# First stage of an AdaLN, attention and FFN kernel computed by a seven-product scheme from batch 1 on

**Profile.** One profiled execution on the slowest core, in us unless ns is written; L12 is line 12 of the kernel. 1 busy time (PEld: TensorE's weight loads), 2 busy tenths in 40 slices (PEclk: granted clock), 3 DMA queues, 4 the chain that ended last, 5 costly groups with the idle time before them and its releaser, 6 DMA issues.

```text
span 1266.4 us, 18880 instructions
## 1 busy us (share of the span) xinstructions
PE 1234.0 (97%) x6960; PEld 1075.5 (85%) x6960; DVE 886.0 (70%) x1117; ACT 506.7 (40%) x823; POOL 462.5 (37%) x202
## 2 busy tenths in 40 slices
PE   7989999999999999999989999999999999999998
PEld 6868888888887888888868879999999999888886
DVE  3686775867768477777784569999888888544443
ACT  3443333242233144544453245555455555422220
POOL 3333333233348243343444443232222222544442
PEclk9999999999999999999999999999999999999999
DMA  8576455565644111111113243315232240342231
GB/s 283 187 236 217 165 199 199 178 209 198 233 174 167 54 54 64 50 50 66 50 50 117 100 166 134 134 67 200 76 126 113 89 152 16 109 159 97 99 99 66
DMA packets 50127, 164.72 MB, mean 130 GB/s; under 512 B 5392, under 2 KB 5520, under 8 KB 50064
## 3 DMA queue, kind: packets, MB, share of 16 engines
q1 hardware_dynamic: 41856, 133.96, 30.8%
q10 hardware_dynamic: 5712, 20.97, 4.2%
q0 software_dynamic: 2496, 8.91, 2.1%
HBM read 126.08 MB, written 37.75 MB: 129 GB/s over the span
## 4 chain that ended last, share of the span: by engine, by line
PE 84%; DVE 10%; issue 3%; ACT 2%; DMA 0%; ACTq 0%; SPq 0%; DVEq 0%; POOLq 0%; POOL 0%
PE psum L432 28%; PE psum L434 27%; PE psum L433 27%; PE psum L595 1%; DVE plain L1555 1%; DVE split L1784 1%; DVE split L1583 1%; DVE plain L1567 1%; ACT split L991 1%; DVE plain L1395 0%; DVE plain L1436 0%; DVE plain L1415 0%; DVE split L1400 0%; DMA plain<-wstream 0%; DVE small L1434 0%
## 5 line engine op out<-in xcount | busy, mean ns | idle before, releaser
L432 PE MATMUL psum<-split 128*128 128x512 f32 (+3 forms) x1936 | 660.5, 341 | 14.4 <-DVE plain L1415 4.8
L434 PE MATMUL psum<-split 128*128 128x512 f32 (+3 forms) x1936 | 649.6, 336 | 0.0
L433 PE MATMUL psum<-split 128*128 128x512 f32 (+3 forms) x1936 | 649.4, 335 | 0.0
L432 PEld LDWEIGHTS psum<-split 128*128 128x128 f32 x1936 | 368.5, 190 | 62.1 <-issue 10.6
L434 PEld LDWEIGHTS psum<-split 128*128 128x128 f32 x1936 | 368.3, 190 | 37.4
L433 PEld LDWEIGHTS psum<-split 128*128 128x128 f32 x1936 | 368.9, 191 | 33.1
L1239 POOL TENSOR_TENSOR split<-plain,split 128x1024 fp32r<-128x1024 f32 x60 | 148.2, 2479 | 109.6 <-ACT split L866 61.3
L1246 POOL TENSOR_TENSOR plain<-plain 128x1024 f32<-128x1024 f32 x32 | 109.2, 3411 | 214.2 <-ACT plain L887 206.7
L1354 POOL TENSOR_TENSOR split<-ffn_raw,split 128x1024 fp32r<-128x1024 f32 x30 | 76.0, 2534 | 233.8 <-ACT split L1140 233.8
L1822 DVE TENSOR_TENSOR m_parts<-plain,m_parts 128x512 fp32r<-128x512 f32 x32 | 68.6, 2150 | 84.6 <-ACT m_parts L1169 84.6
L1364 POOL TENSOR_TENSOR split<-down_raw,split 128x1024 fp32r<-128x1024 f32 x32 | 77.7, 2429 | 87.2 <-ACT split L1178 87.2
(11 more groups left out here) (135 smaller groups left out, 1290.1 us busy)
## 6 DMA issues: line engine op xcount, KB each, us to landing
plain<-wstream SPq DMA_DIRECT2D x60, 512.0 KB, 3.5
ffn_raw<-wstream SPq DMA_DIRECT2D x30, 1024.0 KB, 6.7
plain<-x_t SPq DMA_DIRECT2D x64, 256.0 KB, 2.7
plain<-x_rows SPq DMA_DIRECT2D x32, 512.0 KB, 5.2
out<-plain SPq DMA_DIRECT2D x32, 512.0 KB, 4.1
down_raw<-wstream SPq DMA_DIRECT2D x32, 512.0 KB, 3.4
y_middle<-plain ACTq DMA_DIRECT2D x16, 512.0 KB, 2.7
y_first<-plain ACTq DMA_DIRECT2D x8, 512.0 KB, 5.8
```

Of the source, the lines that this page charges most:

```text
L432: nc.tensor.matmul(out_ap, w_hl[0], x_hl[0], start=start, stop=False, skip_group_check=True)
L433: nc.tensor.matmul(out_ap, w_hl[0], x_hl[1], start=False, stop=False, skip_group_check=True)
L434: return nc.tensor.matmul(out_ap, w_hl[1], x_hl[0], start=False, stop=stop, skip_group_check=True)
```

**Starting point.**

| | before |
|---|---|
| median of 3 runs | 1269.71 us (1268.73 to 1269.83) |
| profiled execution, its own time | 1268.64 us |
| its span in the trace | 1266.4 us |
| TensorE, products | 1234.0 us busy (97%) |
| VectorE | 886.0 us (70%) |
| ScalarE | 506.7 us (40%) |
| GpSimd | 462.5 us (37%) |
| mean DMA rate | 130 GB/s |

**Computes.**

```python
# x (8, 512, 1024), cond (8, 512); b = batch
q_emb = relu(cond @ W3 + b3)
v_sum = sum(x, axis=1, keepdims=True)
y = relu(((512 * x + v_sum) * q_emb[:, None, :]) @ W2 + b2)      # first stage
scores = einsum('btd,d->bt', y, w_router)
# the 64 highest scores of each batch select rows of y: sel (512, 1024)
# h = rmsnorm(sel) -> q, k, v, rope, causal attention over all 512 rows,
# x1 = sel + attn @ wo; processed = x1 + (silu(h2 @ w_gate) * (h2 @ w_up)) @ w_down
# gated = sigmoid(score) * processed + (1 - sigmoid(score)) * sel
out = x + y.at[b, idx].set(gated)
```

**Patch.** For batches 1 to 7 the kernel takes two row tiles (a pair) at once and computes the pair's output by Strassen's scheme in Winograd's form: x of the pair is a 2 by 2 block matrix (row tile, half of the inner dimension), W2 is one too, and seven block products (each 4 inner chunks, 512 columns, 3 part products) replace eight. Four of the operands on the weight side are sums that are made once, in batch 0; four of the seven on the x side are sums made for each pair on VectorE, all seven split by ScalarE (high) and VectorE (low) into a ring of eight slots. Banks are shared by products where two sums need the same addend; ScalarE copies three bank contents to SBUF, VectorE adds the others. In batch 0 the bias is brought into PSUM by products of a one-row operand of ones with the bias row; later ScalarE writes it ("seed") into two banks ahead of each pair. Rectifiers and scores are done for both tiles of a pair. The addition of x is now made by the DMA: x is copied to the output in DRAM, and the store of y accumulates onto it. Part of the modulation of x goes from VectorE to ScalarE, with the sum times q_emb made ahead. The selection runs once for the first six batches and once for the last two, instead of four times for two. hT has another layout, and the wv loads and their parts follow the new buffers.

```diff
+PAIRS = 2 * (BATCH - 1)
+PRODUCTS = 7
+PARTS = PRODUCTS * PAIRS
+MEANS = 2 * (BATCH - 1)
+SEEDS = 2 * PAIRS
+SLOTS = 8
+FIRST_ORDER = (3, 0, 1, 2)
+GROUP_HOME = ((0, 1), (0, 1), (2, 0), (1, 2), (0, 1), (2, 0), (1, 2), (0, 1))
+EARLY = 6
+V_HOME = (0, 2, 3, 1)
...
+        W_B11, W_T1, W_T3, W_BT, W_T2 = (block_at(n, a) for n, a in (
+            ("w_b11", 32), ("w_t1", 76), ("w_t3", 92), ("w_b12_then_t4", 108), ("w_t2", 124)))
+        w_b2 = nc.alloc_sbuf_tensor_at("w_b2", [P, 2, 4, 2, 512], f32r, offset=at(172))
+        W_B21, W_B22 = w_b2[:, 0], w_b2[:, 1]
...
+        def quarter(Q, side, half):
+            b, p = Q // 2 + 1, Q % 2
+            home = x_groups[GROUP_HOME[b][half]].rearrange("p (k n) -> p k n", k=4)
+            j = 2 * p + side
+            return home[:, :, j * P:(j + 1) * P]
+        def part_source(Q, i):
+            return (s1, quarter(Q, 1, 0), quarter(Q, 0, 0), quarter(Q, 0, 1), quarter(Q, 1, 1), s4, s1)[i]
+        def part_slot(n):
+            return parts[:, (n + 6) % SLOTS]
...
+            def bias(b, half):
+                nc.tensor.matmul(bank(b), one_row, bias_once[:, half * 512:half * 512 + 512], start=True, stop=False,
+                                 skip_group_check=True)
             def first_batch():
+                pe.wait_ge(one_ok, 1)
+                pe.wait_ge(d_bias, 16)
+                for b in range(6):
+                    bias(b, b % 2)
                 pe.wait_ge(d_cond, 16)
                 q_emb(0)
+                q_emb(1)
                 for kc in range(KC):
-                    if kc < KC - 1:
-                        q_emb(kc + 1)
                     pe.wait_ge(x_lo, kc + 1)
                     pe.wait_ge(w_lo, kc + 1)
-                    for j in range(TT - 1):
-                        last = y_chunk(0, kc, j, 2 * j)
+                    if kc == KC - 2:
+                        pe.wait_ge(qe_b, KC)
+                        pe.wait_ge(d_bias, 32)
+                        for b in (6, 7):
+                            bias(b, b % 2)
+                    for s in range(3):
+                        last = y_chunk(kc, FIRST_ORDER[s], 2 * s)
                         if kc == KC - 1:
                             last.then_inc(y_mm, 1)
+                    for mo in ((2, 3), (4,), (5,), (6,), (7,), (), (), ())[kc]:
+                        q_emb(mo)
                 for kc in range(KC):
-                    last = y_chunk(0, kc, TT - 1, 6)
+                    last = y_chunk(kc, FIRST_ORDER[3], 6)
                 last.then_inc(y_mm, 1)
-            def y_tile(t, p, j, chunks, final=False):
-                pe.wait_ge(y_biased, t - 1)
-                for kc in range(KC):
-                    if j == 0:
-                        pe.wait_ge(x_lo, chunks + kc + 1)
-                    last = y_chunk(p, kc, j, 2 * (j % 2))
-                    if final:
-                        last.then_inc(w2_used, 1)
-                if not final:
-                    last.then_inc(y_mm, 1)
-            def score_rows(k):
-                pe.wait_ge(y_score, 2 * TT * (k + 1))
-                after(pe, top_mask, k)
+            PRODUCT_W = (W_T1, W_T3, W_B11, W_B21, W_BT, W_B22, W_T2)
+            def product(Pn, i):
+                c = 3 * (Pn % 2)
+                b = (c, c + 1, c + 2, 6, c + 1, c, c + 2)[i]
+                first = i < 4
+                pe.wait_ge(x_lo, KC + PRODUCTS * Pn + i + 1)
+                if Pn == 0 and i in (0, 1, 4, 6):
+                    pe.wait_ge(t_lo, {0: 2, 1: 4, 4: 8, 6: 6}[i])
+                if i == 0:
+                    if Pn == 0:
+                        pe.wait_ge(y_relu, 1)
+                    elif Pn == 1:
+                        pe.wait_ge(y_relu, 3)
+                    else:
+                        pe.wait_ge(y_part, 4 * (Pn - 2) + 3)
+                if i == 2:
+                    if Pn == 0:
+                        pe.wait_ge(y_relu, 2)
+                    elif Pn > 1:
+                        pe.wait_ge(y_part, 4 * (Pn - 2) + 4)
+                if i == 3:
+                    if Pn == 0:
+                        pe.wait_ge(y_relu, TT)
+                    else:
+                        pe.wait_ge(y_copy, 3 * (Pn - 1) + 2)
+                if i == 4:
+                    pe.wait_ge(y_part, 4 * Pn + 1)
+                if i == 6:
+                    pe.wait_ge(y_part, 4 * Pn + 2)
+                if i in (0, 2):
+                    pe.wait_ge(y_seed, 2 * Pn + (1 if i == 0 else 2))
+                part = part_slot(PRODUCTS * Pn + i)
+                wt = PRODUCT_W[i]
+                for k in range(4):
+                    last = three(bank(b), (part[:, k, 0, :], part[:, k, 1, :]), (wt[:, k, 0, :], wt[:, k, 1, :]),
+                                 k == 0 and i in (1, 3), k == 3)
+                last.then_inc(x_used, 1)
...
+            def part_hi(Q, i):
+                n = PRODUCTS * Q + i
+                act.wait_ge(x_mod, KC * (Q // 2 + 2))
+                if i in (0, 1, 5, 6):
+                    act.wait_ge(x_mix, 4 * Q + {0: 1, 1: 2, 6: 3, 5: 4}[i])
+                if n < SLOTS:
+                    act.wait_ge(y_mm, n // 2 + 1)
+                else:
+                    act.wait_ge(x_used, n - SLOTS + 1)
+                nc.scalar.activation(part_slot(n)[:, :, 0, :], part_source(Q, i), ACT.Copy).then_inc(x_hi, 1)
...
+            def seed(Pn):
+                c = 3 * (Pn % 2)
+                if Pn < 2:
+                    act.wait_ge(y_relu, Pn + 1)
+                    act.wait_ge(bias_ok, 1)
+                else:
+                    act.wait_ge(y_part, 4 * (Pn - 2) + 3)
+                nc.scalar.activation(bank(c), bias_step, ACT.Copy).then_inc(y_seed, 1)
+                if Pn < 2:
+                    act.wait_ge(y_relu, Pn + 2)
+                else:
+                    act.wait_ge(y_part, 4 * (Pn - 2) + 4)
+                nc.scalar.activation(bank(c + 2), bias_first, ACT.Copy).then_inc(y_seed, 1)
+            def copy_c(Pn):
+                act.wait_ge(x_used, PRODUCTS * Pn + 2)
+                s = 4 + 2 * Pn
+                act.wait_ge(y_score, s - 2)
+                for u in (s, s + 1):
+                    act.wait_ge(d_y[u % 4], 16 * (u // 4))
+                    act.wait_ge(d_out[u % 4], 16 * (u // 4))
+                nc.scalar.activation(z_tile(s + 1)[:, 512:D], bank(3 * (Pn % 2)), ACT.Copy).then_inc(y_copy, 1)
+            def copy_a(Pn):
+                act.wait_ge(x_used, PRODUCTS * Pn + 4)
+                nc.scalar.activation(z_tile(4 + 2 * Pn)[:, 0:512], bank(6), ACT.Copy).then_inc(y_copy, 1)
+            def copy_b(Pn):
+                act.wait_ge(x_used, PRODUCTS * Pn + 7)
+                b = 3 * (Pn % 2) + 2
+                nc.scalar.activation(z_pairs[Pn % 2][:, 512:1536].rearrange("p (x n) -> p x n", x=2),
+                                     psum[:, b:b + 1, :].broadcast_to([P, 2, 512]), ACT.Copy).then_inc(y_copy, 1)
+            def y_out(Pn):
+                for side in range(2):
+                    s = 4 + 2 * Pn + side
+                    act.wait_ge(y_part, 4 * Pn + 3 + side)
+                    if side == 0:
+                        act.wait_ge(y_part, 4 * Pn + 3)
+                    nc.scalar.activation(z_tile(s), z_tile(s), ACT.Relu).then_inc(y_relu, 1)
+                for side in range(2):
+                    y_store(4 + 2 * Pn + side)
...
-            def x_plus_y(b, j):
-                t = b * TT + j
-                pool.wait_ge(y_relu, t + 1)
-                pool.wait_ge(d_x[j], 16 * b + 16)
-                nc.gpsimd.tensor_tensor(xrow[:, j, :], xrow[:, j, :], y[:, j % 2, :], ALU.add).then_inc(out_row, 1)
+            def x_plus_y(s):
+                b, j = tile_of(s)
+                pool.wait_ge(y_relu, s + 1)
+                pool.wait_ge(d_x[b % 4], 32 * (b // 4) + 32)
+                pool.dma_start(out[bass.ds((b * TT + j) * P, P), :], z_tile(s), accum_op=ALU.add).then_inc(d_out[s % 4], 16)
...
+            def combo_sum(t):
+                dst, a, b, landed, made = ((raw_pair(0, 0), raw_pair(0, 1), raw_pair(0, 0), 2, 0),
+                                           (raw_pair(2, 0), raw_pair(2, 1), raw_pair(2, 0), 4, 0),
+                                           (raw_pair(0, 1), raw_pair(4, 1), raw_pair(0, 1), 6, 1),
+                                           (raw_pair(2, 1), raw_pair(6, 1), raw_pair(2, 1), 8, 2),
+                                           (raw_pair(4, 1), raw_pair(4, 1), raw_pair(0, 0), 8, 3),
+                                           (raw_pair(6, 1), raw_pair(6, 1), raw_pair(2, 0), 8, 4),
+                                           (raw_pair(6, 0), raw_pair(6, 0), raw_pair(6, 1), 8, 6),
+                                           (raw_pair(6, 1), raw_pair(4, 0), raw_pair(4, 1), 8, 7))[t]
+                dve.wait_ge(w_lo, landed)
+                after(dve, t_sum, made)
+                if t == 7:
+                    dve.wait_ge(t_lo, 6)
```

(230 more changed lines are left out.)

701 lines of the change are left out of this document (426 added, 275 removed).

**Outcome.** The kernel now needs 0.5% less time.

The changed kernel takes 1263.06 us (median of 5, 1261.92 to 1264.44) against 1269.71 us before, a ratio of 0.995 with a 95% interval of 0.9935 to 0.9964. It is faster by 6.7 us, 0.5% and clear of the noise, but a fifth of the 32 us that were forecast. The profiled execution took 1261.92 us, its span is 1260.1 us.

A forecast was written before the change was run, and what follows sets the result against it. TensorE was taken to stay the limit. Terms of -38.8 (fewer products), +2 (bias products), +4 (selection and tail) and +1 us (scattered waits) gave about -32 us, so 1238 us, range 1230 to 1252.

The forecast's parts named there:

- 168 products fewer are worth 38.8 us: TensorE, 14 pairs of row tiles: 12 fewer products per pair, 168 in all, take 38.8 us off the path.
- where I had allowed 1: Scattered waits of TensorE: 1 us was added to the sum for them.
- ScalarE and VectorE have room, so TensorE stays the limit: Per pair, ScalarE needs near 15 us and VectorE near 12, within 19.4 us; parts are made up to eight blocks ahead.
- The danger that I named: ScalarE, near 80% loaded, delivers late; each pair grows from 19.4 to 22.5 us, kernel 1274 us; slower was given 0.05.
- Two bias products in batch 0 cost 2.1 us: Two of eight bias products fall among batch 0's products and cost 2.1 us, at the rank product's 1.05 us.
- The other six hide behind the first loads: The other six bias products of batch 0 mostly hide behind the first loads.
- Making the weight sums brings back a stall like the 4.8 us one: Weight combinations, about 20 us of VectorE in batch 0, bring a stall like the 4.8 us one between batches 0 and 1.
- The selection for six batches costs part of 4 us: Selecting for six batches at once, some 12 us of VectorE within a pair or two, shares 4 us of waiting with the tail.
- The tail costs some of these 4 us: A tail longer by a bank copy, second addition and second score shares the estimated 4 us of waiting with the selection.

**Why the prediction was wrong.**

The forecast was 1238 us (range 1230 to 1252) against 1269.7 before; measured were 1263.1. The direction held, the size did not. The main cause: the scheme does save TensorE 36 us in the first stage, but TensorE is made to stand still twice, 8.5 us at 50 us for the load of the bias row and 6.2 us at 333 us for a VectorE that the selection had held back. Each time it then runs several products at 1.2 GHz, and it also starts batch 0 five microseconds later. With the bias row loaded earlier and the selection's rounds left out the same kernel took 1245.4 us, 17.1 of the 25 us that were missing. Leaving out the bias products on top of the earlier load gave 4.3 us; all three were not run together.

- *168 products fewer are worth 38.8 us.* Right, slightly too high. The time per pair of row tiles fell from 22.20 to 19.65 us, 35.6 us over 14 pairs. In the kernel before, products of one run follow each other at 0.227 us, so 168 are 38.1 us. The rest went into short waits for the two additions that free banks: 3.8 us in four waits over the eight pairs that were timed, which is partly made up by transposes and rank products that the timed stretch of the kernel before holds (its products alone would take 21.8 of the 22.20 us). Over the whole stage these waits are 6.4 us in six, where I had allowed 1.
- *ScalarE and VectorE have room, so TensorE stays the limit.* Right on average: 37 and 32 of 50 us busy, TensorE 48, which is 14.6 and 12.5 us a pair where I had counted near 15 and near 12. The danger that I named, ScalarE late by 3 us in every pair, did not come (and its 1274 us were added up wrongly: 3.1 us in each of 14 pairs on top of 1238 are 1281). But both engines work through their queues in order, so one-off work is not spread over the room that the average shows.
- *Two bias products in batch 0 cost 2.1 us.* This step failed most. I priced the products and not what they wait for: before banks 6 and 7 get their bias, the load that spreads the row over 128 partitions must have landed, and it stood in the DMA issuing queue behind the x loads of batch 1, which wait until batch 0's parts are made (49.8 us); it was issued at 51.6 us. The products read only one row, and a load of its own had brought that before the first of them ran at 2.9 us; by the program they wait for the second load since it writes the same buffer. TensorE waited from 50.0 to 58.5 us, the two products took 3.75 us at the 1.2 GHz level, and nine more ran at 0.43 us. That is 8.5 + 3.75 + 1.8 = 14 us in place of 2.1. With that load alone put ahead, batch 1 started 9.8 us sooner and the kernel took 1256.1 us, 6.4 us less. There the two products took 1.98 us, as priced, but eight part products behind them ran at half clock although TensorE had not paused, so their price was still near 3.6 us. A separate buffer for the one row wasn't tried.
- *The other six hide behind the first loads.* They didn't. They held TensorE from 2.9 to 13.4 us, 1.76 us each at half clock, and the products for q_emb stood behind them. Batch 0's first product started at 17.9 us instead of 12.4. I had taken 1.05 us from a product at full clock. With all eight left out, on top of the earlier load, batch 0 started at 12.7 us and the kernel took 1252.3 us, 4.3 us less (of some 8.7 that were freed).
- *Making the weight sums brings back a stall like the 4.8 us one.* Right as a mechanism, but hidden: in the changed kernel TensorE is 14 us late and the wait doesn't occur, since VectorE does its sums (49.7 to 64 us) while TensorE stands still for the bias row and runs slowly behind it. As soon as the bias row came earlier, a wait of 4.2 us appeared in the first pair. Moving the one addition that ended it changed nothing (1246.4 against 1245.4 us): the wait moved one pair on and was 5.2 us. So about 5 us of catching up after batch 0 is owed by VectorE and ScalarE together. Which of the two, or their handovers, sets it wasn't tried.
- *The selection for six batches costs part of 4 us.* Mis-sized. Waits of 0.8 and 6.2 us, a rank product (it spreads the ranks over the partitions) at half clock and nine slow products behind it make 10 us. With the rounds left out the kernel took 1254.0 us, 8.4 us less. Moving only the rank product that waited gave 1260.4 us, a difference that the intervals don't separate from none, since the next product then waited 4.0 us for an addition on the same late VectorE. It is not that six batches are selected at once: the kernel before does eight rounds, too, in 29 us, as the changed one does, and TensorE does not wait there. What differs is that VectorE now has additions and parts to deliver within a pair of row tiles, where before it made parts for a whole batch ahead; that this is why the same rounds now hurt is argued and not shown.
- *The tail costs some of these 4 us.* Not seen: from 345 to 440 us TensorE waits 2.2 us in three waits, against 1.7 us in three before.

The sum closes on marks in the two traces. Batch 1 starts 14.0 us late (83.08 against 69.05): 5.5 us from the later start of batch 0 and 14 for the two bias products and their gap, less the old wait of 4.8 us that is gone, would be 14.7. From there to the transposes of the last selected rows the changed kernel needs 412.69 - 83.08 = 329.6 us, the one before 421.04 - 69.05 = 352.0: 22.4 us less, which is 38.1 less 10 for the selection and about 6 for short waits. Of the net 8.4 us at this mark 6.3 are left in the span; the last 2 went in small amounts behind the stage and were not followed up.

The low clock is part of both prices. The trace of the changed kernel shows the granted clock fall from 1.00 to 0.50 within a pause of 8.5 us and return between 64 and 68 us, after TensorE was busy again. The Trainium skill, page "TensorE: Matmul & The Clock Gate", section "What's actually happening", says that a gate lets through only part of the clock's pulses, depending on how busy the array has recently been. The trace agrees in that the clock fell in the pause and came back with work; but with the bias row loaded earlier it fell to 0.50 at 54 us with no pause, behind two one-row products.

**What to carry to other kernels.**

A saving on the engine that sets the pace arrives only if no in-order queue makes it stand still, so for each new instruction ask first what it waits for and behind what the producer of that stands, and only then how long it takes. A small load that an early instruction waits for must not be issued behind loads that wait for buffers. Serial work like a selection, behind which TensorE did not wait in the kernel before, has to be priced anew when its engine is given additions that free banks. And where a stall is removed, look for the one that it covered: here 9.8 us won at the start of batch 1 were worth 6.4 us in the end, and another 6.2 us were worth 4.3.

**What the runs showed of the hardware.**

A one-row product of 512 columns in plain float32 costs about as much as one with six rows. At full clock two one-row products took 1.98 us (kernel with the earlier bias load) and a six-row rank product 1.12 us as recorded; at half clock two one-row products took 3.75 us and a six-row one 2.04 us.

The first six took 10.57 us, 1.76 us each, as slow as the later ones at half clock. Ten microseconds of such products, and 3.6 us of small ones after them, did not bring TensorE to the high level: the part products that start at 17.86 us still follow each other at 0.43 us until 21.4 us, while the granted clock of 0 to 20 us is printed as 1.00. At the start the spacing tells the clock, not that column.

Such products stood before a fall of the clock, too. In the kernel with the earlier bias load, and in the one that also leaves the selection's rounds out, TensorE was busy without a gap; yet within 2 us of the end of two one-row products the part products went from 0.23 to 0.43 us apart, eight or nine of them. In the one with an addition moved on top of both, which has the same two products, this did not happen; what decides it was not tried.
